# The share of one exponential group per half unit on VectorE, and who rounds for it

**Trace summary.** The page is one execution under the profiler, slowest core; times in us unless marked ns, Lnnn a source line. Parts: engine busy times, 40 slices in busy tenths (PEclk is TensorE's granted clock), DMA queues, the critical chain, the costliest instruction groups (busy, mean ns, idle before and its releaser), DMA issues. The chain is left out here.

```text
span 1654.5 us, 26218 instructions
## 1 busy us (share of the span) xinstructions
PE 1396.9 (84%) x9107; PEld 505.1 (31%) x9107; DVE 1028.5 (62%) x2143; ACT 1327.9 (80%) x1533; POOL 479.7 (29%) x457
## 2 busy tenths in 40 slices
PE   4479999999999999999999997575464648999996
PEld 3212222222222222222222222344133633444443
DVE  6446465554646567565555644576765668988876
ACT  2379999999999999999999997564389834666664
POOL 6401001010100111010010100574651534656665
PEclk8789999999999999999999999797677759999998
DMA  3402000000100000000000000100000008647660
GB/s 88 131 27 52 24 15 16 22 21 6 24 19 12 18 22 21 6 24 19 12 19 20 23 6 21 61 1 1 0 0 1 1 19 179 127 107 160 134 127 28
DMA packets 75897, 66.72 MB, mean 40 GB/s; under 512 B 38230, under 2 KB 53334, under 8 KB 75382
## 3 DMA queue, kind: packets, MB, share of 16 engines
q1 hardware_dynamic: 74860, 64.52, 16.6%
q10 hardware_dynamic: 912, 0.57, 0.1%
HBM read 53.62 MB, written 9.31 MB: 38 GB/s over the span
## 5 line engine op out<-in xcount | busy, mean ns | idle before, releaser
L861 ACT ACTIVATE prob<-ps_s 128x1024 f32<-128x1024 f32 x992 | 921.0, 1055 | 11.8 <-PE ps_s L781 5.0
L806 PE MATMUL ps_o<-prob,vts 128*32 128x512 f32 x3968 | 546.5, 606 | 18.2 <-DVE vec_prob L941 17.2
L781 PE MATMUL ps_s<-qts,kts 64*128 64x512 bf16 x2048 | 344.2, 385 | 24.9 <-ACT prob L861 15.1
L1045 POOL TENSOR_TENSOR ors<-ovar,minus_half 128x4 f32<-128x4 f32 x64 | 92.6, 1447 | 842.3 <-DVE ovar L905 835.4
L781 PEld LDWEIGHTS ps_s<-qts,kts 64*128 64x128 bf16 x2048 | 78.5, 93 | 419.8 <-ACT prob L861 285.3
L2238 POOL TENSOR_TENSOR d_all<-s_sb,d_all 128x512 f16<-128x512 f32 x136 | 158.6, 1166 | 122.7 <-ACT d_all L1800 122.6
L1865 ACT ACTIVATE py_w<-py_w,g_scale 128x512 f32<-128x512 f32 x128 | 84.6, 661 | 70.8 <-PE py_w L1644 70.7
L806 PEld LDWEIGHTS ps_o<-prob,vts 128*32 128x32 f32 x3968 | 81.2, 108 | 185.4 <-issue 185.4
L936 DVE SCALAR_TENSOR_TENSOR series<-series,rest 128x1024 f32<-128x1024 f32 x96 | 117.1, 1220 | 1.2
L885 DVE RECIPROCAL rec<-ps_o 128x8 f32<-128x8 f32 x64 | 13.2, 207 | 160.2 <-PE ps_o L820 159.1
L2114 DVE TENSOR_TENSOR s_sb<-py_w,d_all 128x512 f32<-128x512 f32 x128 | 87.9, 687 | 35.4 <-ACT py_w L1865 30.9
(11 more groups left out here) (310 smaller groups left out, 2011.6 us busy)
## 6 DMA issues: line engine op xcount, KB each, us to landing
d_all<-w_by_expert SPq DMA_DIRECT2D x62, 512.0 KB, 8.1
q_by_part<-q_parts SPq DMA_DIRECT2D x8, 384.0 KB, 2.9
k_by_part<-k_parts SPq DMA_DIRECT2D x8, 384.0 KB, 3.0
kts<-k_by_part SPq DMA_DIRECT2D x32, 96.0 KB
qts<-q_by_part SPq DMA_DIRECT2D x64, 48.0 KB
xs<-in_x SPq DMA_DIRECT2D x8, 256.0 KB, 6.6
kts<-k_by_part SPq DMA_DIRECT2D x32, 64.0 KB
qts<-q_by_part SPq DMA_DIRECT2D x64, 32.0 KB
```

Source lines behind the costliest of these rows:

```text
L781: last = pe.matmul(ps_s[:, 2 * buf + i, :], kts[rows, hp, kt * P:(kt + 1) * P], qts[rows, qp, r * 512:(r + 1) * 512], start=True, stop=True)
L806: mm = pe.matmul(ps_o[VW * j:VW * (j + 1), r, :], vts[:, hp, kt, :], weights, start=(kp == 0), stop=(kp == KP - 1))
L861: act.activation(prob[:, m % RING, :, :].rearrange("p a n -> p (a n)"), ps_s[:, 2 * (n % BUFS):2 * (n % BUFS) + 2, :].rearrange("p a n -> ...
L1045: pool.tensor_tensor(ors[:], ovar[:], minus_half[:], ALU.pow).then_inc(ors_ready, 1)
```

**Timings so far.**

| | kernel before |
|---|---|
| time, median of three | 1651.86 us |
| profiled execution, its time / its span | 1656.22 us / 1654.5 us |
| TensorE busy over the span | 1396.9 us, 84% |
| VectorE busy | 1028.5 us, 62% |
| ScalarE busy | 1327.9 us, 80% |
| GpSimd busy | 479.7 us, 29% |
| 350 to 450 us: TensorE / VectorE / ScalarE / GpSimd busy | 95.92 / 57.55 / 99.11 / 8.84 us of 100 |
| 350 to 450 us: granted TensorE clock | 1.00 of full |
| from 300 to 585.6 us, on VectorE: first step of the series / subtraction / product | 1226 / 1225 / 1225 ns each |
| there too: the two operations that the change moves (L929 / L930) | 683 / 694 ns each |

**Reference program.**

```python
q = (x @ Wq).reshape(b, n, 2 * H, D).transpose(0, 2, 1, 3) * D ** (-0.5)
k = (x @ Wk).reshape(b, n, 2 * H, D).transpose(0, 2, 1, 3)
v = (x @ Wv).reshape(b, n, H, 2 * D).transpose(0, 2, 1, 3)
scores = jnp.einsum('bhqd,bhkd->bhqk', q, k)
attn = jax.nn.softmax(scores, axis=-1).reshape(b, H, 2, n, n)
w_diff = attn[:, :, 0] - lam * attn[:, :, 1]
o = jnp.einsum('bhqk,bhkd->bhqd', w_diff, v)
mu = o.mean(-1, keepdims=True)
var = ((o - mu) ** 2).mean(-1, keepdims=True)
o = (o - mu) * jax.lax.rsqrt(var + LN_EPS) * ln_g + ln_b
```

**Change tried.**

`VEC_HALVES` goes from `(0,)` to `(0, 1)`: one group of 16 is VectorE's in all 64 half units, 64 groups instead of 32. The two operations that round and give the integer part move from VectorE to GpSimd. On VectorE a half unit now runs: evacuate the one before; subtraction, shift, series and product without a break; variance of the one before; take of the next group; normalise. TensorE's last product of a half unit may come one group of scores later. The preparation of weights for later layers is spread over half units four apart instead of one.

```diff
--- before.py
+++ after.py
@@ -45,7 +45,7 @@
 RING = 8
 LAG = 3
 VEC_EVERY = 2
-VEC_HALVES = (0,)
+VEC_HALVES = (0, 1)
 SAFE = 64.0
 KAPPA = 17.0 / 64.0
 LN2 = 0.6931471805599453
@@ -705,6 +705,8 @@
             from_one = sem("from_one")
             vec_chain = sem("vec_chain")
             vec_done = sem("vec_done")
+            rounded = sem("rounded")
+            whole = sem("whole")
             NU = 2 * H
             HALVES = B * NU * 2
             KP = KT // 2
@@ -834,7 +836,8 @@
 
                 def last_group(v):
                     half, kp = v // KP, v % KP
-                    return max(group(half, 2 * kp), group(half, 2 * kp + 1)) if half < HALVES else HALVES * KT
+                    late = kp == KP - 1 and by_vector(half)
+                    return max(group(half, 2 * kp), group(half, 2 * kp + 1)) + late if half < HALVES else HALVES * KT
 
                 pe.wait_ge(from_one, 1)
                 v = 0
@@ -924,10 +927,9 @@
                                       -126.0 * KAPPA, None, ALU.max).then_inc(exp_done[buf], 1)
                     dve.wait_ge(exp_done[buf], n // BUFS + 1)
 
-                def split():
-
-                    vc(dve.tensor_scalar(power[:], rest_2[:], 1.0 / KAPPA, ROUND, ALU.mult, ALU.add))
-                    vc(dve.tensor_scalar(series[:], power[:], ROUND, KAPPA, ALU.subtract, ALU.mult))
+                def split(half):
+
+                    dve.wait_ge(whole, vec_before[half] + 1)
                     vc(dve.tensor_tensor(rest_2[:], rest_2[:], series[:], ALU.subtract))
                     vc(dve.tensor_scalar(power[:].bitcast(I32), power[:].bitcast(I32), 23, None, ALU.logical_shift_left))
 
@@ -943,28 +945,24 @@
 
                 def half_unit(half):
 
-                    if half == HALVES:
+                    if half:
                         evacuate(half - 1)
+                    if half < HALVES and by_vector(half):
+                        split(half)
+                        for k in (4, 3, 2, 1):
+                            horner(k)
+                        put(half)
+                    if half:
                         variance(half - 1)
-                        normalise(half - 1)
-                    elif by_vector(half):
-                        take(half)
-                        if half:
-                            evacuate(half - 1)
-                        split()
-                        horner(4)
-                        horner(3)
-                        if half:
-                            variance(half - 1)
-                        horner(2)
+                    if half < HALVES and by_vector(half):
+                        if half + 1 < HALVES and by_vector(half + 1):
+                            take(half + 1)
                         if half:
                             normalise(half - 1)
-                        horner(1)
-                        put(half)
-                    elif half:
-                        evacuate(half - 1)
-                        variance(half - 1)
+                    else:
                         normalise(half - 1)
+                        if half + 1 < HALVES and by_vector(half + 1):
+                            take(half + 1)
 
                 ch = Chain(dve, prep_chain)
                 t1, t2 = raw(16), raw(20)
@@ -1021,21 +1019,22 @@
                     ch(dve.tensor_tensor(w.kw[:], raw(8), spread_k(w.kn[:]), ALU.mult))
 
                 dve.wait_ge(from_one, 1)
+                take(0)
                 for half in range(HALVES + 1):
                     half_unit(half)
-                    if half == HALVES // 2 + 1:
+                    if half == HALVES // 2 + 3:
                         key_norms()
-                    if half == HALVES // 2 + 2:
+                    if half == HALVES // 2 + 7:
                         mean_sizes()
-                    if half == HALVES // 2 + 3:
+                    if half == HALVES // 2 + 11:
                         output_means()
-                    if half == HALVES // 2 + 4:
+                    if half == HALVES // 2 + 15:
                         query_means()
-                    if half == HALVES // 2 + 5:
+                    if half == HALVES // 2 + 19:
                         up_signs()
-                    if half == HALVES // 2 + 6:
+                    if half == HALVES // 2 + 23:
                         down_signs()
-                    if half == HALVES // 2 + 7:
+                    if half == HALVES // 2 + 27:
                         scaled_keys()
 
             @block.gpsimd
@@ -1044,17 +1043,28 @@
                     pool.wait_ge(ovar_ready, n + 1)
                     pool.tensor_tensor(ors[:], ovar[:], minus_half[:], ALU.pow).then_inc(ors_ready, 1)
 
+                def rounds(half):
+
+                    n = group(half, VEC_KT)
+                    pool.wait_ge(exp_done[n % BUFS], n // BUFS + 1)
+                    pool.tensor_scalar(power[:], rest_2[:], 1.0 / KAPPA, ROUND, ALU.mult, ALU.add).then_inc(rounded, 1)
+                    pool.wait_ge(rounded, vec_before[half] + 1)
+                    pool.tensor_scalar(series[:], power[:], ROUND, KAPPA, ALU.subtract, ALU.mult).then_inc(whole, 1)
+
                 sem.start(pool)
                 pool.sem_inc(from_one, 1)
-                with pool.Fori(0, 2 * NU + 1) as k:
-                    roots(k)
-                pool.wait_ge(prep_norms, 1)
-                pool.tensor_tensor(w.kn[:], w.kn[:], w.mhalf[:, 0:KF], ALU.pow).then_inc(prep_roots, 1)
-                roots(2 * NU + 1)
-                pool.wait_ge(prep_sums, 1)
-                pool.partition_all_reduce(w.aall[:], w.asum[:], P, RADD).then_inc(prep_all, 1)
-                with pool.Fori(2 * NU + 2, 4 * NU) as k:
-                    roots(k)
+                rounds(0)
+                for half in range(HALVES + 1):
+                    if half:
+                        roots(half - 1)
+                    if half + 1 < HALVES and by_vector(half + 1):
+                        rounds(half + 1)
+                    if half == 2 * NU + 3:
+                        pool.wait_ge(prep_norms, 1)
+                        pool.tensor_tensor(w.kn[:], w.kn[:], w.mhalf[:, 0:KF], ALU.pow).then_inc(prep_roots, 1)
+                    if half == 2 * NU + 7:
+                        pool.wait_ge(prep_sums, 1)
+                        pool.partition_all_reduce(w.aall[:], w.asum[:], P, RADD).then_inc(prep_all, 1)
 
 
 def later_layers(nc, a, sem, xs, o_n, ident, w, out):
```

**Outcome.** The kernel now needs 8.0% more time.

The changed kernel takes 1786.12 us (median of four runs, 1782.11 to 1790.14) against 1650.59 us of the kernel before: the ratio is 1.0802, with a 95% interval of 1.0770 to 1.0833. It is 135 us slower.

What follows compares the result with a forecast made beforehand. The VectorE-GpSimd loop was to bound the kernel: 1.25 + 2.2 + 8.2 + 2.4 = 14.1 us, likeliest 14.2 us, saving 12 us over 64 half units, less a little for weight preparation. Forecast 1641 us, 8 in 10 between 1622 and 1672 us.

Steps and rivals of the forecast that it cites:

- ScalarE sets the pace before the change, and would need 13.9 us a half unit after it: Attention: ScalarE's exponentials take 14.39 us a half unit before; with 15 in every half unit ScalarE alone would need 13.93 us.
- gain of 30 us that ScalarE alone would give: Attention: 32 fewer exponentials on ScalarE would gain 29.7 us if ScalarE alone counted; the whole gain was not expected.
- a loop of 14.2 us against 14.39 us: Attention: likeliest period 14.2 us a half unit, 0.2 us under the one before, 12 us over 64 half units.
- a loop between VectorE and GpSimd would close in each half unit: Attention: take, GpSimd's rounding, subtraction to product, then variance before the next take, without overlap, 14.1 us in each half unit.
- The terms of that loop on VectorE: VectorE in each half unit: take 1.25 us, subtraction to product 8.2 us with gaps, variance 2.4 us.
- GpSimd's two operations at 1.0 us each, 2.2 us with the hand-overs: GpSimd's rounding in each half unit: estimated from a one-input operation over 2048 columns that took 1.89 us.
- The strongest way to the other side: GpSimd's two operations take 1.5 us each and the root its longer time: loop about 15 us, kernel near 1690 us.
- the root on GpSimd might delay the rounding: GpSimd, ahead of the rounding: root takes 1.91 us beside a busy VectorE, 1.01 us beside an idle one; loop then 14.7 us.
- the weight preparation gives back a little: Weight preparation, on an engine with little slack after the change, gives back a little of the 12 us gain.

**Why the prediction was wrong.**

The prediction was 1641 us, slightly faster; the kernel took 1786 us. The main cause of the measured outcome: one operation that the change moved to GpSimd, the subtraction of a constant with a multiplication over 128 x 1024, takes 3.65 us there (0.69 us on VectorE before). It lies in a loop that must come round once in every half unit (the span of 16 groups): VectorE takes scores out of PSUM, GpSimd rounds them in two operations, VectorE runs the power series and then the variance of the half unit before, and takes again. The round is 16.6 us, where a half unit took 14.54 us before; 63 times the 2.07 us is 130 of the 135 us by which the medians differ (the two profiled spans differ by 125.8 us). With the same operation written as an addition of the negated constant, and nothing else altered, the kernel took 1637.9 us (ratio 0.9911, 0.9889 to 0.9934).

- **That ScalarE sets the pace before the change, and would need 13.9 us a half unit after it.** The first is right: 99 of 100 us busy. The second left out the idle time between exponentials: (921.0 + 11.8) / 992 is 0.940 us each, so 14.57 us a half unit before and 14.1 us after. With the subtraction gone from GpSimd the takes came 14.2 us apart. The difference of the two, and so the gain of 30 us that ScalarE alone would give, was hardly touched by this slip. The forecast time was: it set a loop of 14.2 us against 14.39 us, 12 us in 64 half units, where against the measured 14.54 us it would have been 22 us. So that 1641 us lies near the 1637.9 us of the kernel with the addition is in part luck; there ScalarE set the pace for most of the attention, and not the loop.
- **That a loop between VectorE and GpSimd would close in each half unit and that none of its pieces overlaps another.** Right. In the trace the five pieces follow one another without a gap and add up to 16.58 us, the distance from take to take.
- **The terms of that loop on VectorE.** Right: take 1.25 us forecast and 1.31 us measured up to GpSimd's start, subtraction to product 8.2 and 8.17 us, variance 2.4 and 2.22 us.
- **GpSimd's two operations at 1.0 us each, 2.2 us with the hand-overs.** This is the step that failed. It was carried over from a type conversion of 2048 columns (1.89 us), as if all one-input operations ran alike. It held for the first (1.12 us) and missed the second by a factor of 3.65; both together took 4.88 us from the first's start to VectorE's subtraction. Put in the prediction's own sum, 1.25 + 4.9 + 8.2 + 2.4 gives 16.8 us. The Trainium skill ("GPSIMD Engine Reference", section 3.1, "Elementwise — side-by-side cycle accounting") says that bodies with up to two operations an element run at 1.03 cycles an element, and its section 1, Specifications, gives a clock of 1.2 GHz: an estimate of 0.88 us for 1024 columns, before the cost of starting one. The traces agree for multiply and add (1.12 us) and add and multiply (1.06 us), and not for the subtraction (3.65 us); there the measurement decides.
- **The strongest way to the other side.** It named the right place, GpSimd's two operations, but gave them 1.5 us each and 1690 us in all. Its sum was also off: with 1.5 us twice and the root at its longer time the prediction's own terms make a loop of 15.7 us and not of about 15 us, so 84 us more than today's 14.39 us a half unit and not 40. A range that stops at 1672 us treated an untried operation on another engine as if its length were known; nothing in the trace of before had a subtraction of a constant on GpSimd.
- **That the root on GpSimd might delay the rounding, 1.91 us beside a busy VectorE.** It didn't. Behind the change it ran next to the take, took 1.03 us on average (1.01 to 1.05 us), and in the round from 402.86 us it ended as the take did (404.07 and 404.08 us).
- **That the weight preparation gives back a little.** The changed kernel's own trace can't show it, but a kernel without the subtraction on GpSimd can: with the addition in its place ScalarE lost 32 x 0.940 = 30 us of work and its stretch of exponentials, from the first start to the last, shortened by only 19 us (929.9 to 910.8 us); 7.5 us of the rest is more idle time of ScalarE (19.3 for 11.8 us) and 3 us longer exponentials (0.932 for 0.928 us each). Of the 10.1 us for which these exponentials waited for scores, 8.0 us fell behind 590 us, where the preparation runs. That it is the cause is not shown, as no kernel without the preparation was run.

The rest of the change was thus worth having: a group on VectorE in every half unit, in the new order. With both moved operations back on VectorE it took 1639.9 us (ratio 0.9925, 0.9896 to 0.9953), and with only the slow one back 1633.3 us (0.9869, 0.9837 to 0.9901). And with the slow operation kept on GpSimd, but VectorE's group in every second half unit only, as before, the time was that of the kernel before: 1648.7 us (0.9982, 0.9962 to 1.0002). It takes both, a long operation and a loop with no room for it.

**What to carry to other kernels.**

Where a change closes a loop over several engines, add up one round and set it against the pace of the busiest engine; shares of busy time don't show such a bound. A term of that sum that comes from another operation than the one in the code is not a measured term: give it a wide range, and look first for a row with the same operation on the same engine. On GpSimd write the subtraction of a constant as the addition of its negative; here this was measured on float32 tiles of 128 x 1024.

**What the runs showed of the hardware that was not expected.**

- GpSimd's operation with constants over 128 x 1024 float32 took 1.06 us for (add, multiply), 1.05 to 1.12 us for (multiply, add), 2.80 us for a subtraction alone and 3.65 us for a pair with a subtraction in either place. On VectorE the pair (subtract, multiply) takes 0.69 us, as long as (multiply, add) with 0.68 us. Why GpSimd is slow at it no run here shows. VectorE isn't in its way: in the round from 402.86 us, VectorE stood still from 404.99 us to the end of the operation at 409.01 us. Nor is every subtraction slow on GpSimd: in the kernel before, the subtraction of one tile from another over 128 x 512 (the first line) took 1.04 us, as long as a multiplication over that size (the second).

```profile
L553 POOL TENSOR_TENSOR xs<-xs,m 128x512 f32<-128x512 f32 x8 | 8.3, 1039 | 0.0
...
L559 POOL TENSOR_TENSOR xn<-xs,rstd 128x512 f32<-128x512 f32 x8 | 8.3, 1039 | 1.1
```

- GpSimd's root over 128 x 4 took 1.91 us in the kernel before when it began 0.17 us behind the start of a series step of VectorE (305.83 us, 1.22 us long, both inputs in SBUF) and ended 0.86 us behind that step's end; next to the take, which reads PSUM, it took 1.03 us. The Trainium skill ("SBUF — State Buffer", section "SBUF: two separate sides") says that a VectorE operation with two SBUF inputs and a GpSimd operation that reads SBUF lock each other out for a whole instruction. The trace agrees: behind the step's end the root needed 0.86 us, a little less than the 1.01 us that it took in the kernel before when VectorE was idle. With the variance moved out of the series this wait was gone (mean of the root 1.45 us before, 1.03 us after).
